# Nine slots instead of seven in the ring that holds blocks of the matrix

## The chip, the cores and the metric

The kernel runs on one core of one Trainium2 chip. The metric is the device time of one execution in microseconds (us), the median over the runs. A core has TensorE (PE, matrix multiply; its weight load is listed apart as PEld), VectorE (DVE), ScalarE (ACT), GpSimd (POOL) and SyncE (SP), and sixteen DMA engines that bring data from the chip's memory (HBM) into the on-chip memory (SBUF). SP does nothing here but issue transfers.

## The reference, cut to what matters

`x` is 8192x64 and `adj` is 8192x8192, all float32. The first layer is a Chebyshev graph convolution of order 3, the second a term that needs `adj @ x` once more:

```python
T_prev, T_curr = x, adj @ x
out = x @ W[0] + T_curr @ W[1]
for k in (2, 3):
    T_next = 2.0 * (adj @ T_curr) - T_prev
    out = out + T_next @ W[k]
    T_prev, T_curr = T_curr, T_next
x = layernorm(x + out + bias)
y = 1.0 - 0.1 * x - 0.01 * sum(x * (adj @ x), axis=1, keepdims=True)
result = layernorm(x + y)
```

So four products with the 256 MB matrix follow one another, and each needs the one before it.

## The kernel before, in words

`adj` is cut into 16x16 blocks of 512x512 numbers, 1024 KB each. A product with a block of row r gives a share of row r of the result. The blocks don't fit on the chip together, so they are streamed. The four products are folded into fewer passes: a sweep that goes down the rows (`DOWN`), a sweep up (`UP2`) and a second sweep down (`DOWN3`), in which an operand that is complete early enough is used for blocks that are on the chip anyway. 638 blocks are loaded in all.

A block is used in one of these ways:

- "split": ScalarE rounds half a block into `a_high` (L431), VectorE puts the rest into `a_low` (L767), and TensorE does twelve matrix products of 128x128 by 512 (L584, L586, L588). There are four half-block places for each (`HALVES`). The block's own place is free once VectorE has read its second half.
- "plain" and "diagonal": TensorE reads the float32 block itself, four matrix products with 64 columns of weights (L596). A diagonal block is kept until the next row has begun, for a second use (`again`).
- "pair": two blocks of two rows are used together (`multiply_pair`, L609), and both places are free after it. `Block`s of kind "y" are loaded for pairs alone.

Each row's sum is turned by TensorE (L667, L699, `turn` and `turn_again`) and finished by VectorE and ScalarE (`post`, `late`).

The order of the program, and so of the stages in time, is: the rows of DOWN (row r has 15-r plain blocks, then r split ones, then the diagonal one), the rows of UP2 (split blocks only), the opening (ten plain blocks: `p.opening`, six blocks, then `p.held`, the four blocks of column 0 in rows 0 to 3), `p.pairs` (the four held blocks a second time in two pairs, and eight other blocks in four pairs), the rows 4 to 15 of DOWN3 (split blocks and pairs mixed), and the closing (`p.closing`: pairs only, the outputs of two rows each are finished and written between them).

All blocks pass through one ring in SBUF, `a_ring` (L296), with `SLOTS` places ("slots") of 8 KB in each of the 128 partitions. `plan` (L229 to L250) walks through the program once with an assumed time for each use, and gives each block a slot: the one whose block has the earliest assumed end. It notes that block as `frees`. SP issues the 638 loads in the order of use and waits before each until the block named by `frees` has been used (L409, L410). As SP is a single queue, a load that waits holds back all later ones, even where their slots are free. Each slot has its own semaphore `s_slot`, on which the user of the block waits.

The loads are one queue of the DMA engines (q1); the outputs and the first loads of `x` and the weights go through ScalarE's queue (q10). No transfer is issued by GpSimd.

Of the kernel before, what the change touches and what calls it, by code (L numbers as in the profile page):

```python
# [21 lines left out]

DOWN, UP2, DOWN3 = range(3)

SLOTS = 7
HALVES = 4
OPEN = 4
FILLED = 17
# [148 lines left out]
def plan(nb):  # L177
# [62 lines left out]

    free_at = [(-1.0, i) for i in range(SLOTS)]
    last_in, uses = [None] * SLOTS, [0] * SLOTS
    for b, begins in loads:
# [32 lines left out]
def chebyshev_program(nc: bass.Bass, a_blocks, x_rows, x_cols, weights, bias, out):  # L276
# [9 lines left out]
    with ExitStack() as ctx:  # L286
        def sb(name, shape, dtype=F32):
            return ctx.enter_context(nc.sbuf_tensor(name, shape, dtype))
# [4 lines left out]
        def sem(name):  # L293
            return ctx.enter_context(nc.semaphore(name))

        a_ring = sb("a_ring", [P, SLOTS, tiles * wide])  # L296
        a_high = sb("a_high", [P, HALVES, half * wide], F32R)
# [39 lines left out]
        s_ready = sem("s_ready")  # L337
        s_slot = [sem(f"s_slot{i}") for i in range(SLOTS)]
        s_high = sem("s_high")
# [603 lines left out]
```

## Time and profile before

| what | us |
|---|---|
| median of 3 runs | 1760.48 (1759.06 to 1761.4) |
| the profiled execution, its own time | 1757.71 |
| its span | 1755.8 |
| TensorE busy | 1664.4 (95%) |
| VectorE busy | 1026.2 (58%) |
| ScalarE busy | 815.6 (46%) |
| DMA | 676.70 MB, mean 385 GB/s |

The busy time of TensorE comes from matmul records with modelled ends: 95% tells where it had no long pauses, not how fast it worked. The page also has a strip of the span in 40 slices. In it the DMA engines stand at 9 tenths nearly everywhere, with lower figures around slices 16 to 18 and 25 to 27. The DMA share can read 1.01 where the engines never pause.

### The profile page before, as it was taken

Reading aid. Unit: us, or ns where it says so; the run is one execution under the profiler, and the core shown is the slowest. Engines: PE = TensorE matmul, PEld = TensorE weight load, DVE = VectorE, ACT = ScalarE, POOL = GpSimd, SP = SyncE. Lnnn points to the kernel's source line nnn. Section 1 sums busy time; section 2 is a strip of 40 time slices with the busy share of each in tenths; the row PEclk is TensorE's granted clock in tenths of the full one; section 3 lists DMA queues with packets and bytes.
Section 4 is the critical chain, followed back from the end, with each engine's and each line's share of the span. In section 5 each row is a group of like instructions: output and inputs, shape, how many; then the busy total and the mean of one; then the engine's idle time right before and its main releaser. Section 6 shows DMA issues by size and latency. Waiting matters only on the chain.

```text
span 1755.8 us, 18964 instructions
## 1 busy us (share of the span) xinstructions
PE 1664.4 (95%) x7600; PEld 1068.6 (61%) x7600; DVE 1026.2 (58%) x1114; ACT 815.6 (46%) x877; POOL 40.1 (2%) x85
## 2 busy tenths in 40 slices
PE   5889999999999999899999999899999999999885
PEld 1234555566677777678888885456566666677432
DVE  0012333455677777588888884366556765667255
ACT  0012223344566666577777772245444554456110
POOL 4200000000000000000000000000000000000000
PEclk9998999999999999999999999999999999999999
DMA  9999999999999998689999997989999999999996
GB/s 377 413 412 404 408 412 412 411 412 409 400 385 382 368 383 336 235 338 365 358 379 365 383 370 299 414 352 384 404 421 421 419 419 418 414 418 412 421 420 260
DMA packets 96680, 676.70 MB, mean 385 GB/s; under 512 B 11344, under 2 KB 13392, under 8 KB 14928
## 3 DMA queue, kind: packets, MB, share of 16 engines
q1 hardware_dynamic: 93152, 671.13, 94.7%
q10 hardware_dynamic: 3440, 4.36, 0.8%
q8 instruction: 60, 0.98, 0.2%
q14 instruction: 28, 0.23, 0.0%
HBM read 673.35 MB, written 2.10 MB: 385 GB/s over the span
## 4 chain that ended last, share of the span: by engine, by line
PE 81%; DMA 13%; DVE 3%; ACT 1%; issue 1%; DVEq 0%; SPq 0%; ACTq 0%
PE acc L584 19%; PE acc L586 18%; PE acc L588 18%; DMA a_ring<-a_blocks 13%; PE acc L596 9%; PE spare L609 5%; PE side L596 3%; PE turned L667 2%; PE side L609 2%; DVE a_low L767 1%; PE turned L699 1%; PE turned L609 1%; PE acc L609 1%; PE turned L660 1%; ACT a_high L431 1%
## 5 line engine op out<-in xcount | busy, mean ns | idle before, releaser
L767 DVE TENSOR_TENSOR a_low<-a_ring,a_high 128x1024 fp32r<-128x1024 f32 x708 | 849.1, 1224 | 362.8 <-ACT a_high L431 344.1
L431 ACT ACTIVATE a_high<-a_ring 128x1024 fp32r<-128x1024 f32 x708 | 734.0, 1057 | 481.9 <-DMA a_ring<-a_blocks 303.3
L584 PE MATMUL acc<-a_high,operand 128*128 128x512 f32 x1416 | 567.7, 401 | 25.5 <-DVE a_low L767 18.4
L586 PE MATMUL acc<-a_low,operand 128*128 128x512 f32 x1416 | 556.5, 393 | 0.0
L588 PE MATMUL acc<-a_high,operand 128*128 128x512 f32 x1416 | 556.1, 393 | 0.0
L584 PEld LDWEIGHTS acc<-a_high,operand 128*128 128x128 f32 x1416 | 268.8, 190 | 116.0 <-DVE a_low L767 39.9
L596 PE MATMUL acc<-a_ring,raw 128*64 128x512 f32 x640 | 298.9, 601 | 25.9 <-DMA a_ring<-a_blocks 25.8
L596 PE MATMUL side<-a_ring,raw 128*64 128x512 f32 x696 | 311.4, 601 | 0.0
L588 PEld LDWEIGHTS acc<-a_high,operand 128*128 128x128 f32 x1416 | 268.6, 190 | 58.2
L586 PEld LDWEIGHTS acc<-a_low,operand 128*128 128x128 f32 x1416 | 269.0, 190 | 53.1
L596 PEld LDWEIGHTS acc<-a_ring,raw 128*64 128x64 f32 x640 | 81.0, 137 | 182.8 <-issue 129.9
L609 PE MATMUL spare<-a_ring,raw 128*64 128x512 f32 x520 | 120.1, 597 | 5.9 <-DMA a_ring<-a_blocks 3.8
L596 PEld LDWEIGHTS side<-a_ring,raw 128*64 128x64 f32 x696 | 84.9, 137 | 18.3 <-issue 18.2
L444 ACT ACTIVATE turn_in<-acc 64x512 f32<-64x512 f32 x28 | 16.6, 591 | 162.5 <-PE side L596 162.4
L776 DVE COPY turn_in<-side 64x512 f32<-64x512 f32 x28 | 19.5, 695 | 114.4 <-PE side L596 112.8
L609 PEld LDWEIGHTS spare<-a_ring,raw 128*64 128x64 f32 x520 | 36.4, 136 | 72.9 <-issue 72.8
L467 ACT ACTIVATE stat<-stat,eps 128x4 f32<-128x4 f32 (+1 forms) x24 | 7.2, 298 | 112.8 <-DVE stat L796 112.8
L609 PE MATMUL side<-a_ring,raw 128*64 128x512 f32 x208 | 50.8, 597 | 1.3 <-DMA a_ring<-a_blocks 1.2
L609 PE MATMUL acc<-a_ring,raw 128*64 128x512 f32 x176 | 40.2, 597 | 9.2 <-DMA a_ring<-a_blocks 9.2
L560 POOL TENSOR_SCALAR total<-raw 128x256 f32<-128x256 f32 x16 | 9.3, 578 | 1593.9 <-DVE operand L783 1524.8
L847 DVE TENSOR_TENSOR raw<-turned,raw 128x256 f32<-128x256 f32 x16 | 6.8, 425 | 61.6 <-PE turned L699 60.6
L473 ACT ACTIVATE again_in<-side 64x512 f32<-64x512 f32 x28 | 16.3, 584 | 52.5 <-PE side L596 52.5
(80 smaller groups left out, 610.1 us busy)
## 6 DMA issues: line engine op xcount, KB each, us to landing
a_ring<-a_blocks SPq DMA_DIRECT2D x638, 1024.0 KB, 10.3
x_turned<-x_cols SPq DMA_DIRECT2D x16, 128.0 KB, 14.3
raw<-x_rows ACTq DMA_DIRECT2D x4, 512.0 KB, 8.2
out<-total ACTq DMA_DIRECT2D x8, 256.0 KB, 9.4
w_all<-weights ACTq DMA_DIRECT2D x2, 64.0 KB, 19.8
bias_all<-bias ACTq DMA_DIRECT2D x1, 32.0 KB, 24.0
```

The source lines that it names most:

```text
L431: act.activation(a_high[:, n % HALVES, :], a_ring[:, b.slot, part], ACT.Copy).then_inc(s_high, 1)
L444: act.activation(turn_in[low, place, :], acc[low, row.place, :], ACT.Copy).then_inc(s_turn_a, 1)
L584: nc.tensor.matmul(acc[:, row.place, :], rounded, a_high[:, n % HALVES, part], start=first and t == 0, stop=False, skip_group_check=True)
L586: nc.tensor.matmul(acc[:, row.place, :], rounded, a_low[:, n % HALVES, part], start=False, stop=False, skip_group_check=True)
L588: last = nc.tensor.matmul(acc[:, row.place, :], rest, a_high[:, n % HALVES, part], start=False, stop=False, skip_group_check=True)
L596: last = nc.tensor.matmul(to, source[:, t, :], a_ring[:, b.slot, t * wide:(t + 1) * wide], start=first and t < 2, stop=False, skip_group_c ...
L609: last = nc.tensor.matmul(group_bank(one.r // 2, part), raw[:, one.c, t, :], a_ring[:, one.slot, t * wide:(t + 1) * wide], start=one.r not ...
L660: nc.tensor.matmul(turned[:, bank, t, 0:feat], x_turned[:, row.r % 2, t * P:(t + 1) * P], w_x[:], start=t == 0, stop=False, skip_group_che ...
L667: last = nc.tensor.matmul(turned[:, bank, t, 0:n], turn_in[:, place, t * P:(t + 1) * P], w[:], start=t == 0 and row.sweep != DOWN, stop=Fa ...
L699: last = nc.tensor.matmul(turned[:, bank, t, 0:n], again_in[:, row.place, t * P:(t + 1) * P], w[:], start=t == 0, stop=False, skip_group_c ...
L767: nc.vector.tensor_tensor(a_low[:, n % HALVES, :], a_ring[:, b.slot, part], a_high[:, n % HALVES, :], ALU.subtract).then_inc(s_low, 1)
L776: nc.vector.tensor_copy(turn_in[high, place, :], side[high, side_of(row), :]).then_inc(s_turn_d, 1)
```

## The change

The ring gets two more slots. Everything that depends on `SLOTS` follows: the size of `a_ring`, the number of slot semaphores, and the slot and the `frees` that `plan` gives each block. The order of the loads and of all work stays as it is. The two slots take 16 KB in each partition. They lie in the room that was set aside for transfers whose descriptors are made on the chip; this reservation is cut to 1024 bytes by the argument added where the program is created.

```diff
-SLOTS = 7
+SLOTS = 9
...
-    nc = bacc.Bacc("TRN2", target_bir_lowering=False, num_devices=1)
+    nc = bacc.Bacc("TRN2", target_bir_lowering=False, num_devices=1, dynamic_dma_scratch_size=1024)
```

## Rows read from the trace of the kernel before

**Rows 1.** Stages: window, length, busy of each engine (count), granted clock, DMA share, GB/s.
```profile
0.00:366.00 366.00, 323.66 (x1462) 154.16 (x1463) 90.42 (x112) 78.35 (x92) 30.83 (x69) 0.98 1.01 407
366.00:700.00 334.00, 331.16 (x1530) 239.21 (x1529) 235.28 (x223) 202.21 (x209) 0.00 (x0) 1.00 0.96 383
700.00:1087.00 387.00, 378.09 (x1716) 299.61 (x1714) 308.79 (x296) 267.61 (x281) 0.00 (x0) 0.99 0.91 352
1087.00:1096.00 9.00, 6.95 (x44) 4.06 (x40) 6.55 (x18) 1.81 (x4) 0.53 (x2) 1.00 0.02 10
1096.00:1142.00 46.00, 41.48 (x184) 19.86 (x183) 19.07 (x29) 12.22 (x15) 1.10 (x3) 1.00 0.99 409
1142.00:1254.00 112.00, 109.07 (x491) 67.59 (x491) 73.21 (x92) 52.97 (x61) 4.36 (x4) 0.98 0.92 372
1254.00:1638.00 384.00, 384.00 (x1754) 246.20 (x1752) 241.55 (x259) 191.18 (x200) 2.85 (x7) 1.00 1.01 418
1638.00:1741.00 103.00, 85.77 (x414) 36.04 (x414) 45.45 (x80) 8.35 (x18) 0.41 (x1) 1.00 0.99 410
```

**Rows 2.** Chain of waits in order of time: start, length, what; pieces that are transfers.
```profile
353.33 9.21 DMA a_ring<-a_blocks
...
1099.79 6.85 DMA a_ring<-a_blocks
...
1110.84 13.17 DMA a_ring<-a_blocks
...
1127.83 12.56 DMA a_ring<-a_blocks
...
1638.91 12.31 DMA a_ring<-a_blocks
...
1727.98 12.31 DMA a_ring<-a_blocks
```

**Rows 3.** Waits of SP, 1076 to 1100: total, times, longest.
```profile
SPq L410 <- PE spare L609: 19.1, 2, 15.3
```

**Rows 4.** TensorE in order of time, 1099 to 1144, idle before it in brackets.
```profile
1106.78 3.65 PE L609 MATMUL spare<-a_ring,raw 128*64 128x512 f32 x16 [0.16 <-DMA a_ring<-a_blocks]
1111.70 3.65 PE L609 MATMUL spare<-a_ring,raw 128*64 128x512 f32 x16 [1.26 <-DMA a_ring<-a_blocks]
...
1116.45 0.50 PE L584 MATMUL acc<-a_high,operand 128*128 128x512 f32 x1 [0.96 <-DVE a_low L767]
...
1124.14 3.65 PE L609 MATMUL spare<-a_ring,raw 128*64 128x512 f32 x16 [1.05 <-DMA a_ring<-a_blocks]
1128.88 0.50 PE L584 MATMUL acc<-a_high,operand 128*128 128x512 f32 x1 [1.08 <-DVE a_low L767]
...
1143.72 1.14 PE L667 MATMUL turned<-w_t,turn_in 128*128 128x64 f32 x8 [1.50 <-DVE turn_in L776]
```

**Rows 5.** Stages as in rows 1: two short stretches in which DMA never pauses.
```profile
58.00:90.00 32.00, 28.60 (x134) 9.64 (x133) 1.89 (x5) 1.57 (x3) 0.00 (x0) 1.00 1.01 421
1280.00:1320.00 40.00, 40.00 (x183) 23.87 (x180) 22.57 (x23) 20.09 (x21) 0.41 (x1) 1.00 1.01 421
```

**Rows 6.** Block loads: issue to landing in 0 to 100, 1142 to 1254 and 1254 to 1638.
```profile
DMA to landing us min/median/max: 10.0/16.3/23.5
...
DMA to landing us min/median/max: 4.7/8.8/15.0
...
DMA to landing us min/median/max: 6.0/11.2/15.2
```

**Rows 7.** Waits in 1254 to 1638: engine, line, waited for: total, times, longest.
```profile
ACT a_high L431 <- DMA a_ring<-a_blocks: 125.9, 39, 8.0
```

## The prediction

> **What bounds the kernel now.** I read the stages first. The DMA engines, not TensorE alone, set the pace, and they do so in some stages only [rows 1]. The reader should go down the columns of share and GB/s. To 366 us DMA never pauses (1.01) while TensorE has gaps. From 366 to 1087 TensorE is the bound, and DMA pauses at shares of 0.96 and 0.91. From 1087 to 1096 DMA stands still (0.02). From 1096 to 1142 DMA is full again and TensorE is busy in only 41.5 of 46 us. From 1142 to 1254 DMA pauses once more (0.92, 372 GB/s). From 1254 to 1638 both are full, 384.00 of 384 us for TensorE and 1.01 for DMA. From 1638 to 1741, the closing, TensorE is busy in 85.8 of 103 us and DMA is full.
>
> The chain of waits agrees [rows 2]. Block transfers are on it up to 353.33+9.21, then none until 1099.79, then three in a row to 1140.39, then none until 1638.91, then again until the last landing at 1727.98+12.31 = 1740.3. So there are three stretches bound by DMA: the start, 1100 to 1140, and the closing. Between them TensorE is the bound, and DMA could work ahead there but for one thing: all slots are taken. A slot more is worth something only where a stretch in which DMA had to pause, because the ring was full, is followed by one in which TensorE waits for a landing.
>
> **The price of one block.** 1024 KB is 1.0486 MB. In two stretches in which DMA never pauses it moves 421 GB/s [rows 5], so a block is 2.49 us. Two slots more let DMA be at most two blocks further ahead: 2 x 2.49 = 4.98 us for each time that a full ring is followed by a bound transfer.
>
> **The start, 0 to 366.** DMA never pauses, so the ring is never full of landed blocks, and nothing is worked ahead. Nothing is gained. From 366 to 1087 TensorE is the bound and doesn't wait for blocks (no transfer on the chain), so nothing is gained in time either, but the two extra slots are filled there, from DMA time that is idle today (334 us at 0.96 and 387 us at 0.91).
>
> **First gain, 1096 to 1142.** The opening is where the ring is tightest. The four blocks of column 0 in rows 0 to 3 (`p.held`) stay in their slots until their second use as pairs. That leaves three of seven slots, which take the next three blocks. The eighth load must wait for the first pair, which itself waits for the normalised row 0. SP shows it: one wait of 15.3 us [rows 3], ending at about 1095 when that pair is done. DMA runs dry behind it, the 9 us at share 0.02 [rows 1]. When SP goes on, everything that follows is a chain of landings. With nine slots five remain beside the held blocks. The two loads that wait today take slots freed by the last opening blocks, ahead of the hold, and the load two places on is the one that waits until 1095. The hold ends when it does today, since TensorE and VectorE set it. So from there each block lands two transfers earlier, 4.98 us.
>
> How much of that can TensorE use? Its idle time there [rows 4] is 0.16 + 1.26 + 0.96 + 1.05 + 1.08 + 1.50 = 6.01 us. The last item is a copy of VectorE that stands behind a split whose block landed at 1140.4; some 0.7 us of it is the copy itself and stays. That leaves 5.3 us, more than 4.98. The bounds of this term are 0 and 6.0; I take the smaller of the two limits, 4.98. It is not lost again before 1638: no transfer is on the chain, TensorE is busy in all 384 us from 1254 on, and the row work of VectorE and ScalarE moves with TensorE. What is late next, around 1145, is the chain of VectorE's `post`, which moves too.
>
> **Second gain, at the closing.** After the first gain TensorE and DMA have both moved by 4.98 us, so their distance is as today. From 1142 to 1254 DMA pauses today: at 372 instead of 421 GB/s it works 112 x 372/421 = 99.0 us and is idle for 13.0. With two slots more it fills 4.98 of these 13.0 us and pauses for the rest. After 1254 it never pauses long, so it keeps the two blocks: when TensorE enters the closing, 4.98 us earlier, the loads are 9.96 us earlier. ScalarE's waits for landings [rows 7], 125.9 us that cost nothing today since TensorE isn't kept, should mostly go. In the closing DMA is the bound, and TensorE has 103 - 85.8 = 17.2 us of slack to catch up the missing 4.98. So the last landing, and with it the end, comes 9.96 us earlier. The bounds of this second term are 0 (the lead is lost to a hold somewhere in the rows) and 13.0 (the whole pause). Both ends are far, and I take the two slots' worth, 4.98, because the lead can't exceed the slots.
>
> **Other parts of the edit.** No transfer is issued by GpSimd, and the page's queues are q1 and q10, both hardware, beside the loading of instructions. Smaller room for descriptors then costs nothing; if it did, the cost would be a build that fails, not time. The number of loads, instructions and bytes is unchanged. The order of SP's queue stays too. The small transfers of `x_cols` are issued up to two blocks earlier, and their buffers' last use lies a row back, so their wait has some six blocks to spare.
>
> One rule speaks against the change. First the row: the shortest time from issue to landing is 4.7 us [rows 6], less than two blocks' transfer time, so three loads on their way keep the engines busy, and seven slots are more than enough for that. The Trainium skill, "DMA: Bandwidth & Descriptors", section "Anatomy of one DMA", gives each transfer a fixed part of about 2.0 us beside its bytes, fitted for transfers issued from GpSimd; a block would by that be 4.4 us, an estimate from the page. By that rule depth is for hiding the fixed part, and is paid off already: the ninth slot would give nothing. Row and rule agree on the latency. They differ in what follows, since here the slots also carry a stock from a stage with idle DMA into one without.
>
> **The sum.** 1757.71 - 4.98 - 4.98 = 1747.75 us for a profiled execution. The median of the runs is 2.77 us above the profiled one, so 1760.48 - 9.96 = 1750.5.
>
> **Rivals.**
> - One gain of the two, 1760.48 - 4.98 = 1755.5. The second would be missing if diagonal blocks, which keep a slot long, held the lead down, or the slots of `plan` made SP wait for a block that ends late. For it: SP is one queue, and the assumed times of `plan` aren't those of the chip. Against it: the long holds are there today too, with seven slots. The first would be missing if VectorE's row work were what keeps TensorE at 1111 to 1144; against it, three of the six gaps are put down to DMA directly. Chance 0.16.
> - Depth gives nothing, 1760.5. Slots would only hide latency, and the chain's transfers, 12.3 to 13.2 us long [rows 2], are a matter of rate and not of the slot's release. For it: DMA's share in the three bound stretches is full. Against it: the 9 us at share 0.02, which are a matter of slots alone, and the 13 us after it. That the change doesn't do what it says (two slots never used) is in here. Chance 0.07.
> - Slower: more transfers on their way lower the rate. For it: 0 to 366, with the longest way to landing (median 16.3 us [rows 6]), moves 407 GB/s, and 1254 to 1638, with 11.2 us, moves 418. If nine slots cost as much again, 2.7%, on the 366 + 487 us that are bound by DMA or nearly so, it would be 23 us, less 9.96: 1773.5. It decides from a loss of 9.96/853 = 1.2% on. Against it: between the small transfers of `x_cols` the early stage reaches the same 421 GB/s as the late one [rows 5]. Chance 0.04.
> - More than two blocks, 1745 or less, if DMA lost time in 1254 to 1741 to the ring in small pieces (418 and 410 instead of 421 GB/s, 5.4 us in all). Chance 0.04.
>
> **How the numbers follow.** The forecast has 0.69, with its own range 1748.5 to 1753. A measurement of this kernel can tell some 0.2%, 3.5 us. Faster by more than that are the forecast, the one-gain rival and the last: 0.69 + 0.16 + 0.04 = 0.89. Within 0.2%: 0.07. Slower: 0.04. The range that should hold the time 8 times in 10 takes in the one-gain case: 1747.5 to 1756.5.
>
> **What would show each step.** The pause at 1087 to 1096 stays where it is, and the stage before it is not shorter. TensorE's gaps between 1106 and 1119 vanish, and later ones move 5 us earlier, and the block that lands at 1140.4 lands near 1135.4. DMA's idle time before the stage in which both are full falls from 13 to about 8 us. ScalarE's waits for landings in the mixed rows mostly vanish. The closing begins near 1633 and the last block lands near 1730.3, with DMA at about 410 GB/s in it as today. The forecast is wrong if the closing begins at 1638 (first gain missing), if it begins at 1633 and the last landing is at 1735 (second missing), or if GB/s in full stretches is under 416.

## The result, and the profile after

With nine slots the kernel takes 1745.43 us (median of 6, 1743.76 to 1747.79) against 1759.05 us for the kernel before in the same set of runs. The ratio is 0.9923 (95% interval 0.9912 to 0.9934), so it is 13.6 us faster, between 11.6 and 15.5. Forecast were 10.0 us and a time of 1750.5. The way was right, and the time lies below the range, 1747.5 to 1756.5.

These are lines of the changed kernel's page: the strips of granted clock and DMA in 40 slices, the chain of waits by engine, and the loads:

```profile
span 1742.0 us, 18964 instructions
...
PEclk9999999999999999999999999999999999999998
DMA  9999999999999998689999999899999999999996
...
PE 82%; DMA 12%; DVE 3%; ACT 1%; issue 1%; DVEq 0%; SPq 0%; ACTq 0%
...
a_ring<-a_blocks SPq DMA_DIRECT2D x638, 1024.0 KB, 11.5
```

A block is now on its way for 11.5 us instead of 10.3 (median), since it is issued earlier and queues longer. The stages answer to [rows 1]; the windows from 1096 on are moved to where the stages lie now:

```profile
0.00:366.00 366.00, 323.01 (x1465) 152.64 (x1466) 91.14 (x113) 79.14 (x93) 30.77 (x69) 0.99 1.01 408
366.00:700.00 334.00, 331.16 (x1530) 239.22 (x1529) 235.19 (x223) 202.01 (x208) 0.00 (x0) 1.00 0.97 388
700.00:1087.00 387.00, 378.09 (x1718) 299.45 (x1717) 308.71 (x297) 267.90 (x280) 0.00 (x0) 0.99 0.91 352
1087.00:1096.00 9.00, 6.95 (x43) 3.85 (x43) 7.02 (x19) 1.08 (x3) 0.81 (x2) 1.00 0.12 15
1096.00:1137.00 41.00, 40.86 (x189) 20.18 (x186) 20.83 (x30) 15.00 (x17) 0.81 (x2) 1.00 1.01 421
1137.00:1249.00 112.00, 109.03 (x499) 67.71 (x499) 72.49 (x91) 52.45 (x61) 5.27 (x4) 1.00 0.96 397
1249.00:1630.00 381.00, 381.00 (x1737) 243.66 (x1735) 240.23 (x257) 189.73 (x198) 9.21 (x7) 1.00 1.01 418
1630.00:1730.00 100.00, 90.91 (x426) 37.57 (x424) 45.46 (x80) 8.35 (x18) 0.41 (x1) 0.97 0.97 402
```

Up to 1096 TensorE's times have not changed, and DMA pauses at the same place. From 366 to 700 DMA moves 388 instead of 383 GB/s; over 334 us that is 1.7 MB more, close to the two blocks (2.1 MB) that fill the new slots there. From 1096 on TensorE, which was busy in 41.48 of 46 us, is busy in 40.86 of 41. In the stage behind it DMA moves 397 instead of 372 GB/s. The chain of waits holds three transfers from 1100 on where it held eight, five of which stand in [rows 2]:

```profile
1118.98 13.53 DMA a_ring<-a_blocks
...
1653.72 14.58 DMA a_ring<-a_blocks
...
1710.08 16.34 DMA a_ring<-a_blocks
```

The block whose landing ended the last transfer of the opening at 1140.4 lands at 1132.5, and the last block of all at 1726.4 instead of 1740.3. SP's long wait is the same to a tenth, as in [rows 3]; it only holds back another load:

```profile
SPq L410 <- PE spare L609: 19.1, 2, 15.3
```

ScalarE's waits for landings in the mixed rows, with the window moved to 1249 to 1630, have shrunk from the 125.9 us of [rows 7] to a third:

```profile
ACT a_high L431 <- DMA a_ring<-a_blocks: 42.2, 22, 5.3
```

### The profile page after: what moved, and what is told of

It reads as the page before. It is cut to its first block, busy times and chain, and to the rows that moved or that the text cites. A ratio compares the mean times of both kernels' runs of the same rounds, so it can differ in the third digit from the quotient of the medians.

```text
span 1742.0 us, 18964 instructions
## 1 busy us (share of the span) xinstructions
PE 1662.4 (95%) x7600; PEld 1065.2 (61%) x7600; DVE 1027.0 (59%) x1114; ACT 816.5 (47%) x877; POOL 47.3 (3%) x85
## 4 chain that ended last, share of the span: by engine, by line
PE 82%; DMA 12%; DVE 3%; ACT 1%; issue 1%; DVEq 0%; SPq 0%; ACTq 0%
PE acc L584 19%; PE acc L586 18%; PE acc L588 18%; DMA a_ring<-a_blocks 12%; PE acc L596 8%; PE spare L609 6%; PE side L596 3%; PE turned L667 2%; PE side L609 2%; DVE a_low L767 1%; PE turned L609 1%; PE turned L699 1%; PE acc L609 1%; PE turned L660 1%; ACT a_high L431 1%
## 5 line engine op out<-in xcount | busy, mean ns | idle before, releaser
L444 ACT ACTIVATE turn_in<-acc 64x512 f32<-64x512 f32 x28 | 16.5, 590 | 198.8 <-PE side L596 198.8
L560 POOL TENSOR_SCALAR total<-raw 128x256 f32<-128x256 f32 x16 | 16.5, 1031 | 1577.1 <-DVE operand L783 1510.7
## 6 DMA issues: line engine op xcount, KB each, us to landing
a_ring<-a_blocks SPq DMA_DIRECT2D x638, 1024.0 KB, 11.5
```

The costliest lines, as they stand in the source:

```text
L444: act.activation(turn_in[low, place, :], acc[low, row.place, :], ACT.Copy).then_inc(s_turn_a, 1)
```

## The experiments

Three questions were open: whether the two gains are there one by one and have the size of two blocks; whether the room plays a part; and where the time beyond 10 us comes from. Each time stands beside runs of the kernel before on the same chip.

### The room alone

```diff
-SLOTS = 9
+SLOTS = 7
```

This is against the changed kernel, so only the argument of the program's creation differs from the kernel before.

> Seven slots as before, with only the reservation cut to 1024 bytes. Theory A (all of the 13.6 us comes from the slots): no change, within 1.5 us of before, and the last block lands near 1740.3 as in the trace of before. Theory B (the part beyond the forecast 10 us comes from the room, or from where it moves the buffers): 3 to 4 us faster than before, with the stage 0 to 366 already shorter.

Measured: 1757.73 us (11 runs) against 1757.97, ratio 0.9999 (0.9990 to 1.0007). Theory B falls. The last block lands at 1741.0. The room's share is within 2 us of nothing, and the gain is the slots'.

### Eight slots

```diff
-SLOTS = 9
+SLOTS = 8
```

> Eight slots, the reservation cut. Theory A (each slot is worth one block's transfer, 2.49 us, in each of two places, and what goes beyond that comes from short stalls of the loads that a deeper queue bridges): about 5 us from the two places plus a part of the rest, 5 to 8.5 us faster than before. Theory B (a lead of two blocks is what counts, for instance since held blocks are used in pairs, so that one slot more is nearly worthless at the opening): 2.5 us or less. Theory C (all of it grows linearly with the slots): 6.8 us.

Measured: 1752.06 us against 1757.97, ratio 0.9965 (0.9951 to 0.9978), 5.9 us faster by the medians, 3.9 to 8.6 by the interval. One slot does about half of what two do, so a lead of one block counts, and theory B falls. A and C can't be told apart by this.

### Nine slots up to the opening, seven after it

This and the next edits are against the changed kernel.

```diff
+FEWER_FROM = 404
...
     for b, begins in loads:
+        if len(p.loads) == FEWER_FROM:
+            free_at = [e if e[1] < 7 else (float("inf"), e[1]) for e in free_at]
         at, i = min(free_at)
```

> Nine slots up to the 404th load (the opening and the first blocks of row 4 of DOWN3), seven from there on. Theory A: the gain at the opening alone is left, with the small one of the start, 5 to 8 us faster than before; in the trace the pairs after the held blocks end some 5 us earlier against the end of the held pair, and the closing begins and ends by the same amount earlier. Rival (there is only one lead, which is won once and spent once): all of the 13.6 us or none.

Measured: 1753.01 us against 1757.97, ratio 0.9969 (0.9959 to 0.9979), 5.4 us faster by the ratio (3.7 to 7.2). Theory A holds, and the rival falls. In this kernel's chain of waits the closing is bound by transfers again from 1635 on, one after the other, as before the change:

```profile
1120.44 13.55 DMA a_ring<-a_blocks
...
1635.20 12.72 DMA a_ring<-a_blocks
1652.11 10.71 DMA a_ring<-a_blocks
1667.02 10.80 DMA a_ring<-a_blocks
```

### Seven slots up to the opening, nine after it

```diff
+MORE_FROM = 404
...
+    free_at[7:] = [(float("inf"), i) for i in (7, 8)]
     for b, begins in loads:
+        if len(p.loads) == MORE_FROM:
+            free_at[7:] = [(-1.0, i) for i in (7, 8)]
         at, i = min(free_at)
```

> Seven slots up to the 404th load, nine from there on. Theory A: the second gain alone, two blocks, 5 us, and up to 1 us more in the closing: 4.5 to 6.5 us faster than before; the closing begins when it does today (1638) and the last block lands about 5 us earlier. Rival (the lead before the closing needs the opening's): under 2 us.

Measured: 1752.36 us against 1757.97, ratio 0.9968 (0.9955 to 0.9980), 5.6 us faster (3.5 to 7.9). The rival falls: the lead for the closing doesn't need the opening's. In this trace the opening is as slow as before, and the stage after it fills the lead; the first two stages from 1096 on are

```profile
1096.00:1142.00 46.00, 41.62 (x188) 20.22 (x187) 18.48 (x27) 12.72 (x15) 0.81 (x2) 1.00 0.99 405
1142.00:1254.00 112.00, 108.00 (x488) 66.62 (x487) 71.55 (x92) 51.58 (x59) 5.27 (x4) 0.98 0.95 389
```

The two leads are two gains, each of its own. Together they make 11 us by the ratios, and not 13.6; each of the three numbers is known to some 2 us.

### The two extra slots too early and too late

The same edit as for early9, with seven slots from the 300th load on:

> Nine slots up to the 300th load, in the stage UP2, seven from there on. Both theories: nothing is won from the start, within 1.5 us of before, since the lead of two blocks is spent before TensorE waits for a landing. Rival (the 0.7 us that the changed kernel is ahead at 366 is due to the slots): 1 us faster, and TensorE is ahead of every trace of seven slots at 366.

Measured: 1758.11 us against 1757.87, ratio 1.0001 (0.9992 to 1.0010). A lead that is given up before TensorE waits for a landing is worth nothing that can be seen. The time alone doesn't exclude the rival's 1 us, but the trace does: TensorE ends the half block near 366 at 365.75 us, and at 365.64 to 366.59 in the traces with seven slots there.

The same edit as for late9, with nine slots from the 452nd load on:

> Seven slots up to the 452nd load and nine from there on, where TensorE and the DMA engines are both full. Theory A (the lead for the closing is filled out of the pauses of DMA at 1142 to 1254): too late, within 1 us of before. Rival (the slots are worth their 5 us wherever they stand before the closing): as late9, 5.6 us faster.

Measured: 1755.12 us against 1757.77, ratio 0.9983 (0.9975 to 0.9992), 2.7 us faster (1.4 to 4.4). This is between the two, so neither was right as written. This is the stage in which both engines are full:

```profile
1254.00:1638.00 384.00, 383.88 (x1752) 246.07 (x1752) 241.78 (x259) 191.43 (x201) 2.85 (x7) 1.00 1.01 421
```

It moves 421 GB/s, where the kernel before moves 418 [rows 1]. Over 384 us those 3 GB/s are 384 x 3/421 = 2.7 us. If they were pauses that the full ring causes, a lead could be filled out of them; that isn't shown. Where the ring is full, few blocks are on their way. The landings that come late with fewer than three on their way add up to 1.1 us in this stage in the trace of before, to 0.0 to 2.5 in room7, seven_b and start9, and to nothing here. The rest is single landings that are late with three or more on their way, 4.3 us in before and 2.3 here; those differ between executions (see the last section). So the ring's short pauses can be a part of the 2.7 us, and where the rest comes from stays open. What is sure is that half of late9's gain is lost if the slots come after the pauses at 1142 to 1254.

### The changed kernel again, and the kernel before again

> The changed kernel again, on the chip of these runs. The parts alone gave 5.0 us (early9) and 5.6 us (late9), 10.6 together. Theory V (the two leads are worth 4.98 us each, and the rest of the 13.6 us is a difference between the executions that were compared: where a stretch of TensorE at half clock and a fetch of instructions fall): 10 to 11.5 us faster than before, and in the trace a stretch at half clock near 1150 or stalls of landings that the first trace did not have. Theory S (the two parts help each other, since nine slots throughout also remove the pause that lets the clock fall near 1150): 12.5 us or more again, and again no half clock near 1150.

Measured: 1747.33 us against 1757.87, ratio 0.9935 (0.9921 to 0.9948), 11.4 us faster by the ratio (9.1 to 13.9). The time lies in theory V's range, though theory S's is not excluded, and the trace shows no half clock near 1150, as theory S has it.

> The changed kernel a third time, for its trace alone. Theory V: the time at which the held pair is done, the clock near 1150 and the landings that come late differ from the first trace by 1 to 2 us; the distance from the end of the held pair (about 1095) to the end of the first split block of row 4 of DOWN3 does not. Theory S: no half clock near 1150, as in the first.

> The kernel before once more, for its trace. Theory V: against the first trace of before it moves by up to 1.5 us at the start, near 1140 and in the last 60 us, with the same seven slots. Theory S: it repeats the first trace within 0.3 us everywhere.

> The changed kernel on the chip of this call, to stand beside slots10. 10 to 13.6 us faster than before. Theory S (nine slots leave no half clock near 1150): none in its trace. Theory V: half clock near 1150 in one of four traces at least.

Measured: nine_b 1747.08 us in one run, seven_b 1760.08 in one run, nine_c 1745.19 us against 1757.77 with ratio 0.9925 (0.9912 to 0.9939), 12.6 us by the medians. Over all sets the kernel before has a median of 1758.07 us in 54 runs, and the changed one 1746.04 in 17: 12.0 us. That is between the two theories, so the times alone don't choose. The trace of seven_b differs from that of before by 1.3 us at "row 4" in the table below, as theory V allows, and by 2.4 at the last landing, more than either theory allows.

These traces and the others can be laid side by side. In the table, "held pair" is the end of the first pair of held blocks, "row 4" the moment at which VectorE has read the last of the first split block of row 4, which TensorE uses after five more pairs. Both are semaphore times from the traces. The last column tells whether the granted clock falls to half (1.2 instead of 2.4 GHz).

| kernel | slots there | held pair | row 4 | between | last landing | clock 1140 to 1160 |
|---|---|---|---|---|---|---|
| before | 7 | 1095.15 | 1117.55 | 22.40 | 1740.3 | falls |
| seven_b | 7 | 1095.22 | 1118.87 | 23.65 | 1742.7 | falls |
| room7 | 7 | 1094.57 | 1116.60 | 22.03 | 1741.0 | falls |
| start9 | 7 | 1094.31 | 1117.14 | 22.83 | 1738.4 | stays |
| late9 | 7 | 1095.61 | 1117.59 | 21.98 | 1734.9 | falls |
| late9_452 | 7 | 1095.36 | 1117.65 | 22.29 | 1738.3 | falls |
| slots8 | 8 | 1095.41 | 1115.10 | 19.69 | 1734.6 | falls |
| early9 | 9 | 1095.53 | 1112.63 | 17.10 | 1736.0 | falls |
| changed | 9 | 1094.07 | 1111.16 | 17.09 | 1726.4 | stays |
| nine_again | 9 | 1095.01 | 1112.22 | 17.21 | 1727.3 | stays |
| nine_b | 9 | 1095.50 | 1112.76 | 17.26 | 1729.7 | stays |
| nine_c | 9 | 1095.85 | 1112.88 | 17.03 | 1727.9 | stays |
| slots10 | 10 | 1095.86 | 1110.43 | 14.57 | 1725.8 | stays |

Three things follow. The held pair's end lies at 1094.1 to 1095.9 whatever the slots, so the 1.1 us by which the first trace of the changed kernel was ahead there is chance, and theory V is right in that. The distance to row 4 is 22.5 us (mean of six) with seven slots and 17.1 (mean of five) with nine. That is 5.4 us, 0.4 more than two blocks (0.2 of it is seven_b, where a landing at 1107.9 is late); with eight slots it is 2.8 and with ten 8.0. And the clock falls unevenly: it falls to half near 1150 in five of six kernels with seven slots there, and in both with eight slots or nine early, but in none of the five with nine or ten throughout. Theory S is right in that, but its reason isn't shown: up to the 404th load, which lands at 1131.5, early9 is the changed kernel, and the clock falls in it all the same; and start9 has the pauses of seven slots, and the clock doesn't fall.

What such a fall costs is seen in the first split block after VectorE's `post`. First its first matrix products in the trace of room7, with the clock at half, then the same ones in that of the changed kernel, at full clock:

```profile
1150.26 0.53 PE L584 MATMUL acc<-a_high,operand 128*128 128x512 f32 x1 [2.32 <-DVE a_low L767]
1150.60 0.62 PE L586 MATMUL acc<-a_low,operand 128*128 128x512 f32 x1
1151.01 0.63 PE L588 MATMUL acc<-a_high,operand 128*128 128x512 f32 x1
1151.44 0.63 PE L584 MATMUL acc<-a_high,operand 128*128 128x512 f32 x1
```

```profile
1144.80 0.50 PE L584 MATMUL acc<-a_high,operand 128*128 128x512 f32 x1 [2.34 <-DVE a_low L767]
1145.14 0.40 PE L586 MATMUL acc<-a_low,operand 128*128 128x512 f32 x1
1145.37 0.40 PE L588 MATMUL acc<-a_high,operand 128*128 128x512 f32 x1
1145.61 0.40 PE L584 MATMUL acc<-a_high,operand 128*128 128x512 f32 x1
```

One starts 0.43 us after the other instead of 0.23. And the same two kernels, the windows 1140 to 1160, room7 first:

```profile
1140.00:1160.00 20.00, 17.64 (x74) 11.02 (x72) 12.76 (x18) 9.97 (x12) 1.32 (x1) 0.91 0.92 372
```

```profile
1140.00:1160.00 20.00, 17.51 (x80) 10.02 (x79) 10.55 (x16) 8.63 (x11) 1.32 (x1) 1.00 1.01 420
```

The mean clock of 0.91 is a stretch of 3.4 us at half speed. Between the blocks before and after it, TensorE falls back by 1.4 to 1.6 us in room7, seven_b, late9, late9_452, slots8 and early9, and by less than 0.1 in the four traces of the changed kernel and in start9. The trace of before has a fall as well, from 1144.6 on. It lies on matrix products too, but TensorE would have waited for VectorE behind them, and that wait is shorter by as much, 0.72 instead of 2.3 us:

```profile
1144.63 0.78 PE L584 MATMUL acc<-a_high,operand 128*128 128x512 f32 x1
1145.20 0.63 PE L586 MATMUL acc<-a_low,operand 128*128 128x512 f32 x1
1145.63 0.63 PE L588 MATMUL acc<-a_high,operand 128*128 128x512 f32 x1
...
1152.67 0.50 PE L584 MATMUL acc<-a_high,operand 128*128 128x512 f32 x1 [0.72 <-DVE a_low L767]
```

In its place before has a landing that came 1.5 us late, at 1140.4; the same landing is 0.9 us late in late9 and in nine_b. The rows of room7 and of the changed kernel show a pause of 2.3 us of TensorE just ahead in both, with the fall and without, so the pause alone doesn't decide. The Trainium skill, "TensorE: Matmul & The Clock Gate", section "Part 1: The HAM clock gate", says that the clock follows recent activity as seen in a free-running window, so that the same program can meet it differently. The rows agree: near 1091 us the clock falls in nine_again and nine_b, where it costs 1.7 us, and not in the other two traces of the changed kernel.

### Ten slots

The tenth slot takes the place of arrays that only the sweep down uses, and joins at the 300th load. SP waits, before the first load into it, until their last readers are through.

```diff
-SLOTS = 9
+SLOTS = 10
+SHARED, SHARED_FROM = 9, 300
...
+    free_at[SHARED] = (float("inf"), SHARED)
...
+        if len(p.loads) == SHARED_FROM:
+            free_at[free_at.index((float("inf"), SHARED))] = (-1.0, SHARED)
...
-        x_turned = sb("x_turned", [feat, 2, wide])
-        t1_raw = sb("t1_raw", [P, tiles, feat])
+        x_turned = a_ring[0:feat, SHARED, 0:2 * wide].rearrange("p (r w) -> p r w", r=2)
+        t1_raw = a_ring[:, SHARED, 1024:1280].rearrange("p (t f) -> p t f", t=tiles)
...
+                elif k >= SHARED_FROM:
+                    sp.wait_ge(s_turned, p.down[-1].again_turn + 1)
+                    sp.wait_ge(s_operand, nb)
```

(and `w_all`, `w_x`, `w_t1`, `w_t2` in the same way)

> Ten slots. The tenth takes the room of arrays that only the sweep down uses (x_turned, t1_raw and four arrays of weights) and joins at the 300th load, in UP2. Theory A (a slot is worth one block's transfer, 2.49 us, in each of two places): 5 us faster than nine slots on the same chip, 16 to 17 us faster than before; the pairs after the held blocks end 2.5 us earlier than with nine. Rival (nine slots already cover TensorE's gaps at 1096 to 1142, 6.01 us in the trace of before, of which 4.98 are used): at most 1 us more at the opening, 2.5 us at the closing, so 3 to 3.5 us faster than nine.

Measured: 1741.27 us against 1757.77 for the kernel before, ratio 0.9900 (0.9886 to 0.9913), and against 1745.19 for nine slots on the same chip. It beats both kernels, by 16.5 and 3.9 us by the medians. The rival is nearer than theory A, but each ratio is known to some 2 us, and the times alone don't choose; the trace does. The opening's landings do come another 2.6 us earlier (the table), but TensorE was busy in 40.86 of 41 us with nine slots and has little left to gain. Counted from the end of the held pair, it ends the last split block ahead of the turn (L667) after 47.2 us with seven slots (mean of six), 41.9 with nine (five) and 41.6 with ten. Here it is busy all the time:

```profile
1096.00:1142.00 46.00, 46.00 (x215) 24.41 (x215) 25.25 (x36) 16.53 (x18) 0.81 (x2) 1.00 0.99 408
```

## Why the prediction was right and where it was wrong

- **The start gives nothing.** Right. The stage 0 to 366 is the same, 408 against 407 GB/s, and start9 is equal to the kernel before.
- **The hold and the pause at 1087 to 1096.** Right. The wait of 15.3 us and the pause stay, and the blocks behind them land two places earlier.
- **First gain, 4.98 us.** The mechanism is right (early9: 5.4 us), the landings are 5.4 us earlier, 0.4 more than two blocks. The block that was to land near 1135.4 landed at 1132.5; 1.1 us of these 2.9 is the earlier end of the held pair and 1.5 the late landing in the trace of before, both chance.
- **TensorE's gaps.** The bound of what it can use was set at 5.3 to 6.0 us. The gaps did vanish, and TensorE gained 47.2 - 41.9 = 5.3 us there. Ten slots show the bound: 2.6 us more of landings gave it 0.3 more.
- **Second gain, 4.98 us.** Right in its size (late9: 5.6 us) and in its place, the pauses at 1142 to 1254, whose 13.0 us of idle time were to become 8; with 397 GB/s they are 112 x (1 - 397/421) = 6.4. One detail is open: by "after 1254 it never pauses long" slots that join at the 452nd load should have given nothing, and late9_452 gave 2.7 us, only a part of which the traces place. The rival "more than two blocks" rests on the same small pieces. They are not what makes the whole larger than its parts, since late9 has them too.
- **The room costs nothing.** Right within 2 us (room7: 0.9999).
- **The closing.** It was to begin near 1633 and to end near 1730.3. TensorE enters it 7.9 us earlier than before by the first trace and 5.4 to 6.8 in the three others, not 4.98, and the last landing is at 1726.4 in the first trace and 1727.3 to 1729.7 in the three others. The 402 GB/s in the window of the closing are no slower DMA: its last 3.6 us lie behind the last landing, and over the other 96.4 us it is 417, against 410 forecast.
- **The sum.** Here is the failed step, and it has two parts. The time was missed by 5.1 us: 2.4 by the number that the sum starts from, 2.1 by the gain (12.0 instead of 9.96), and 0.6 because the six runs of the result lie that much below the median of all 17.
- **What the sum starts from.** The median of 1760.48 came from three runs. The kernel before takes 1758.07 in 54 runs. This alone put the time outside the range: from 1758.07 the same range would reach from 1745.1 to 1754.1 and hold it. The range held the unknown costs, but nothing for how well three runs fix the start.
- **The missing term.** The sum had two terms for the gain. A third was taken as nothing: TensorE's clock. In the traces with seven slots there the half clock near 1150 comes in five of six and costs 1.4 to 1.6 us (in that of before it cost nothing, and the late landing cost as much); in the four of the changed kernel it does not occur. I had priced what DMA and TensorE wait for, and taken TensorE's speed as given, although the rows had the clock at 0.98 in the stage 1142 to 1254 [rows 1]. So 9.96 + 0.4 + 1.5 = 11.9 us, beside the 12.0 us measured over all runs. This sum is put together from traces after the result; no run changes the clock and nothing else. The times alone can't show the term: the parts, in whose traces the clock falls, make 11.0 us, the whole 12.0, and each part is known to 2 us.
- **The slower rival.** A deeper queue doesn't lower the rate: 408 GB/s in the start, 421 from 1096 on, 418 in the full stage, as before. The Trainium skill, "DMA: Bandwidth & Descriptors", section "Anatomy of one DMA", gives each transfer a fixed part of about 2 us. What the prediction worked out from it, that depth was paid off already, holds for the rate in these rows and didn't decide, since the slots served as a stock.

What stays open is whether the slots keep the clock up, or whether it is chance. The traces of early9 (half clock at 1146) and nine_b (none) have the same landings up to the 404th block, the next one 1.0 us apart, and the same busy time of TensorE from 1100 to 1146 (43.75 and 43.73 us). They differ in where the pause of 2.3 us begins, at 1144.0 and at 1144.9. So small shifts can decide. Over thirteen traces the fall and the number of slots go together; that one causes the other isn't shown.

## What to carry to other kernels

In a stream that is bound by transfers in some stages and by an engine in others, a slot more in the ring is worth one transfer for each time that a stage with a full ring is followed by one in which the engine waits for landings. Count those passages in the table of stages and in the chain of waits, and look for blocks that are held, since they are slots missing just there. The smaller the effect, the more runs the starting time needs: three were not enough for an effect of 12 us in 1758. And look in several traces whether the clock falls near the place that is to change, before and after; a fall there can be worth as much as a part of the gain.

## What the runs showed of the hardware

- One block of 1 MB costs 2.49 us with three and with eight transfers on their way; the rate didn't depend on the depth.
- A stretch of 3.4 us of TensorE at half clock costs 1.4 to 1.7 us where it falls on matrix products (starts 0.43 us apart instead of 0.23), and nothing where a wait stands behind them that can shrink (in before 0.72 instead of 2.3 us). In executions of the same program it can fall or not (near 1091, in two of the four traces of the changed kernel).
- Single landings come 0.5 to 1.7 us late, counted from 2.49 us after the one before, at times that differ between executions of the same program. Most follow a transfer of 16 KB for instructions: in the thirteen traces, between 1100 and 1740 us, 78 of the 101 landings that are over 0.45 us late with three or more blocks on their way come less than 5 us after one began (in before 1140.4 after 1137.5). About three quarters of these transfers (222 of 298) have no such landing behind them.
